# Laying the graph network's rows ready in DRAM: a turned copy of every new state, batch 1 normalised one stage earlier, and another way between partitions

**Profile.** One profiled execution on the slowest core, in us unless ns is written; L12 is line 12 of the kernel. 1 busy time (PEld: TensorE's weight loads), 2 busy tenths in 40 slices (PEclk: granted clock), 3 DMA queues, 4 the chain that ended last, 5 costly groups with the idle time before them and its releaser, 6 DMA issues. The chain is left out here.

```text
span 1565.2 us, 21018 instructions
## 1 busy us (share of the span) xinstructions
PE 1439.7 (92%) x7333; PEld 1203.6 (77%) x7333; DVE 1019.7 (65%) x2110; ACT 756.5 (48%) x1291; POOL 46.3 (3%) x49
## 2 busy tenths in 40 slices
PE   5899999999888999996899999689999997799994
PEld 4899999999766777775677777567777875678773
DVE  4697877778356777574776665576666647455566
ACT  3899998998333444332244443134444313343331
POOL 0000000000000000000000000000000000000000
PEclk8999999999998999998999999889999998999997
DMA  6002111113043221313322223323221332111121
GB/s 202 28 15 68 54 54 41 54 54 108 15 118 85 68 58 45 87 54 113 84 68 61 66 58 93 108 66 76 58 58 41 87 103 54 54 27 28 27 81 54
DMA packets 107839, 104.55 MB, mean 67 GB/s; under 512 B 40288, under 2 KB 98400, under 8 KB 105696
## 3 DMA queue, kind: packets, MB, share of 16 engines
q1 hardware_dynamic: 107744, 103.33, 23.8%
HBM read 47.72 MB, written 24.12 MB: 46 GB/s over the span
## 5 line engine op out<-in xcount | busy, mean ns | idle before, releaser
L1034 PE MATMUL lower<-adjT_hi,state_hi 128*128 128x512 f32 x768 | 304.9, 397 | 12.8 <-issue 7.1
L1034 PE MATMUL lower<-adjT_hi,state_lo 128*128 128x512 f32 x768 | 304.4, 396 | 0.0
L1059 PE MATMUL upper<-aT_hi,gate_hi 128*128 128x512 f32 x384 | 158.2, 412 | 58.5 <-ACT adj_rows L1193 46.7
L1034 PEld LDWEIGHTS lower<-adjT_hi,state_hi 128*128 128x128 f32 x768 | 144.9, 189 | 49.7 <-issue 13.1
L1034 PEld LDWEIGHTS lower<-adjT_hi,state_lo 128*128 128x128 f32 x768 | 144.8, 189 | 35.6
L1059 PE MATMUL upper<-aT_hi,gate_lo 128*128 128x512 f32 x384 | 156.5, 407 | 0.0
L1059 PE MATMUL upper<-aT_lo,gate_hi 128*128 128x512 f32 x384 | 156.3, 407 | 0.0
L1354 DVE SCALAR_TENSOR_TENSOR reset<-reset,adj_rows 128x512 f32<-128x512 f32 x96 | 64.9, 688 | 138.2 <-ACT reset L1203 138.2
L1159 ACT ACTIVATE aT_hi<-lower 128x512 fp32r<-128x512 f32 x96 | 56.5, 596 | 184.3 <-PE lower L1034 184.3
L1059 PEld LDWEIGHTS upper<-aT_hi,gate_hi 128*128 128x128 f32 x384 | 75.1, 195 | 82.2 <-ACT adj_rows L1193 49.3
L1222 ACT ACTIVATE cand<-lower,bias 128x512 f32<-128x512 f32 x96 | 66.2, 690 | 140.3 <-DVE adj_rows L1383 101.8
(11 more groups left out here) (146 smaller groups left out, 3284.3 us busy)
## 6 DMA issues: line engine op xcount, KB each, us to landing
state_rows<-late_rows SPq DMA_DIRECT2D x368, 64.0 KB, 2.1
state_rows<-x_rows SPq DMA_DIRECT2D x8, 1024.0 KB, 4.8
x_in<-in_x_dram SPq DMA_DIRECT2D x7, 1024.0 KB, 7.3
mixed_rows<-mixed SPq DMA_DIRECT2D x14, 512.0 KB, 3.2
x_rows<-mixed_rows SPq DMA_DIRECT2D x28, 256.0 KB, 4.3
x_rows<-in_x_dram SPq DMA_DIRECT2D x28, 256.0 KB, 4.3
x_rows<-x_rows SPq DMA_DIRECT2D x28, 256.0 KB, 3.2
adj_rows<-late_rows SPq DMA_DIRECT2D x112, 64.0 KB, 2.0
```

The costliest lines, as they stand in the source:

```text
L1034: last = nc.tensor.matmul(lower[q][:, :], w, m, start=(i == 0), stop=(i == len(prods) - 1))
L1059: last = nc.tensor.matmul(bank_, w, m, start=(start and i == 0), stop=(stop and i == len(prods) - 1), skip_group_check=True)
```

**Old kernel.**

- median of 3 runs: 1564.08 us
- profiled execution's own time: 1567.0 us, span 1565.2 us
- mean granted TensorE clock: 0.962
- PE (TensorE matmul) busy: 1439.7 us, 92%
- DVE (VectorE) busy: 1019.7 us, 65%
- ACT (ScalarE) busy: 756.5 us, 48%
- DMA packets, traffic: 107839, 104.55 MB
- state_rows<-late_rows transfers: 368 of 64 KB, 2.1 us each to landing
- adj_rows<-late_rows transfers: 112 of 64 KB, 2.0 us each

**Computes.**

```python
def layer0(x, W, a, beta, mask):                       # attention
    h = einsum('bnc,cf->bnf', x, W)
    e = leaky_relu(s1[:, :, None] + s2[:, None, :]) * mask   # s1, s2: h times the halves of a
    h_prime = einsum('bij,bjf->bif', softmax(e, axis=2), h)
    return elu(h_prime + beta * h)

def layer1(h, adj, ...):                               # gated, three steps
    for _ in range(3):
        a = einsum('nm,bmd->bnd', adj, h)                # in and out matrix are the same
        av = concatenate([a, a], axis=-1)
        z = sigmoid(av @ w3 + h @ u3 + biases)
        r = sigmoid(av @ w4 + h @ u3 + biases)
        hv = tanh(av @ w5 + (r * h) @ u5 + biases)
        h = (1 - z) * h + z * hv
    return h

x = layernorm(x + layer0(x, W, a, beta, adj))
x = layernorm(x + layer1(x, adj, ...))
```

**Patch.** The normalised rows are kept in DRAM twice, as plain rows (x1) and with their 32x32 blocks turned (x1_turned); VectorE turns them when it makes them (turn_rows in the attention stage, unit_turn in the gated one). Batch 1 is joined, normalised, turned and stored in the attention stage as batch 0 is. In the gated stage a new batch's hT is loaded from x1_turned in 8 transfers, batch 0's too, so TensorE no longer turns the first state. The next rows go to state_rows at the start of the turn; a finished state comes back to another tile (landing, where result was), its residual straight to result, which now lies in x_rows. The way between partitions is two transfers to a DRAM tensor (passing) and four back, in the place of 16 between SBUF tiles. VectorE splits new rows ahead of the old batch's residual and norm. The last batch's norm and store run in two halves. VectorE's batch loop in the attention stage and SyncE's loops are written out.

```diff
@@ attention stage, sync @@
+        def store_rows(b, g):
+
+            tiles = slice(g * GROUP, (g + 1) * GROUP)
+            sp.wait_ge(x1_ready, 2 * b + g + 1)
+            sp.dma_start(x1_out[b, :, tiles, :], x1[:, tiles, :]).then_inc(stored[g], 16)
+
+        def store_turned(b, g):
+
+            tiles = slice(g * GROUP, (g + 1) * GROUP)
+            sp.wait_ge(x1_turned_ready, 2 * b + g + 1)
+            sp.dma_start(x1_turned_out[b, :, :, tiles, :], x1_turned[:, g]).then_inc(turned_stored[g], 16)
+
...
@@ attention stage, vector @@
-        def normalise(g):
-
-            dve.wait_ge(rstd_ready, g + 1)
+        def normalise(b, g):
+
+            if b:
+                dve.wait_ge(stored[g], 16 * b)
+            dve.wait_ge(rstd_ready, 2 * b + g + 1)
             for t in range(GROUP):
-                last = nc.vector.tensor_scalar(x1[:, :, g * GROUP + t, :], blocks(mixed[:, g * GROUP + t, :]),
-                                               moments[:, g, t, 0:1], rstd[:, g, t:t + 1], ALU.subtract, ALU.mult)
+                at = g * GROUP + t
+                last = nc.vector.tensor_scalar(x1[:, at, :], mixed[:, at, :], moments[:, g, t, 0:1], rstd[:, g, t:t + 1],
+                                               ALU.subtract, ALU.mult)
             last.then_inc(x1_ready, 1)
+
+        def turn_rows(b, g):
+
+            tiles = slice(g * GROUP, (g + 1) * GROUP)
+            if b:
+                dve.wait_ge(turned_stored[g], 16 * b)
+            dve.wait_ge(x1_ready, 2 * b + g + 1)
+            nc.vector.transpose(x1_turned[:, g], tile_blocks(x1[:, tiles, :])).then_inc(x1_turned_ready, 1)
 
...
-        EARLY = {(0, 4): (join_parts, 0), (0, 6): (join_parts, 1), (1, 0): (join_parts, 2), (1, 1): (normalise, 0), (1, 3): (take_stats, 1), (1, 5): (normalise, 1)}
-        LATE = {(0, 6): (take_stats, 0), (0, 7): (take_moments, 0), (1, 0): (take_variance, 0), (1, 2): (join_parts, 3),
-                (1, 3): (take_moments, 1), (1, 4): (take_variance, 1)}
+        EARLY_AT = {(0, 4): (join_parts, 0), (0, 6): (join_parts, 1), (1, 0): (join_parts, 2), (1, 1): (normalise, 0),
+                    (1, 3): (take_stats, 1), (1, 5): (normalise, 1)}
+        LATE_AT = {(0, 6): (take_stats, 0), (0, 7): (take_moments, 0), (1, 0): (take_variance, 0), (1, 1): (turn_rows, 0),
+                   (1, 2): (join_parts, 3), (1, 3): (take_moments, 1), (1, 4): (take_variance, 1), (1, 5): (turn_rows, 1)}
+        EARLY, LATE = ({(b + at, it): (stage, b, part) for b in range(2) for (at, it), (stage, part) in table.items()}
+                       for table in (EARLY_AT, LATE_AT))
...
-        steps(0, 0, range(NT), True)
...
-        with dve.Fori(1, BATCHES // 2 - 1) as pair:
...
+        for b in range(BATCHES - 1):
+            steps(b, b % 2, range(NT), True)
...
@@ gated stage, sync @@
     z_tanh = adj_rows[:, 4:6, :]
-    result = adj_rows[:, 6:8, :].rearrange("p a (t f) -> p (a t) f", f=FEAT)
-
-
-    last_rows = hT[0].rearrange("p a n -> p (a n)").rearrange("p (k t a) -> p k t a", k=BLOCKS, t=NT)
...
+        def save_unit(b, q):
...
+            sp.wait_ge(x1_ready, unit(b, q) + 1)
+            sp.dma_start(x1[b, :, quarter(q), :], unit_x[w]).then_inc(x1_saved[w], 16)
+            sp.wait_ge(unit_turned, unit(b, q) + 1)
+            sp.dma_start(x1_turned[b, :, :, quarter(q), :], unit_turned_rows[w]).then_inc(turned_saved[w], 16)
...
+        def bring_back(n, to):
+
+            for c in range(HALVES):
+                js = slice(2 * c, 2 * c + 2)
+                sp.wait_ge(state_turned, 4 * n - 2 + 2 * c)
+                sp.dma_start(passing[:, :, js, :].rearrange("k p j n -> p k j n"), turned_blocks[:, :, js, :]).then_inc(passed, 16)
+            sp.wait_ge(passed, 32 * n)
+            for j in range(ROWS):
+                src = passing[:, :, j, :].rearrange("k (i b) n -> b (k i) n", b=SUB)
+                dst = to[SUB * j:SUB * (j + 1), :, :, :].rearrange("b k i n -> b (k i) n")
+                sp.dma_start(dst, src).then_inc(back_loaded, 16)
...
-        def bring_back(n):
-
-            known(4 * n + 4, 4 * n - 2, 4 * n)
...
-            for j in range(ROWS):
-                if j % 2 == 0:
-                    sp.wait_ge(state_turned, 4 * n - 4 + j + 2)
-                for i in range(ROWS):
-                    src = turned[SUB * i:SUB * (i + 1), :, :, :].rearrange("p (k j) t a -> p k j (t a)", k=KC)[:, :, j, :]
-                    dst = rows[SUB * j:SUB * (j + 1), :, :, :].rearrange("p (k i) t a -> p k i (t a)", k=KC)[:, :, i, :]
-                    sp.dma_start(dst, src).then_inc(back_loaded, 16)
-
...
         def set_state(s, b):
 
-            sp.wait_ge(rows_turned, KC * b)
-            for j in range(ROWS):
-                for i in range(ROWS):
-                    src = turned[SUB * j:SUB * (j + 1), :, :, :].rearrange("p (k i) t b -> p k i (t b)", k=KC)[:, :, i, :]
-                    sp.dma_start(hT[s][SUB * i:SUB * (i + 1), :, j * FEAT:(j + 1) * FEAT], src).then_inc(hT_loaded, 16)
+            src = x1_turned[b].rearrange("(j a) (k i) t b -> k i a j (t b)", a=SUB, i=ROWS)
+            for i in range(ROWS):
+                for k in range(KC):
+                    sp.dma_start(hT[s][SUB * i:SUB * (i + 1), k, :].rearrange("a (j n) -> a j n", j=ROWS), src[k, i]).then_inc(hT_loaded[s], 16)
...
+            b, coming = finished(pair, j), next_batch(pair, j)
+            changing = j in (0, TURNS - 1) and coming < BATCHES
+            if changing:
+                load_rows(n, coming)
+                if n == 0:
+                    sp.wait_ge(adj_free, 1)
+                    set_state(0, 0)
+                else:
+                    sp.wait_ge(state_turned, 4 * n)
+                set_state((j + 1) % 2, coming)
+            if b is not None and b >= 0:
+                load_residual(b)
+                if b:
+                    sp.wait_ge(y_ready, 4 * b)
+                bring_back(n, landed_rows)
+            elif n:
+                sp.wait_ge(h_lo_ready, 4 * n + 4)
+                bring_back(n, rows_blocks)
+            for b_, q in units_of(pair, j):
+                save_unit(b_, q)
+            if b is not None and b >= 0:
+                store(b)
+            if j < TURNS - 1:
+                if j == 0 and pair and units_of(pair, 1):
+                    sp.wait_ge(stored, 16 * (b + 1))
+                for b_, q in units_of(pair, j + 1):
                     load_unit(b_, q)
-            if first:
-                set_state(1, 1)
...
@@ gated stage, tensor @@
-            def turn_first():
-
-                for q, (c, k) in enumerate(PIECES):
-                    for t in range(PER_BANK):
-                        dst = upper[q][:, t * P:(t + 1) * P]
-                        nc.tensor.matmul(dst, h_hi[:, c * PER_BANK + t, chunk(k)], ident_r[:, :], start=(t == 0), stop=False,
-                                         skip_group_check=True)
-                        last = nc.tensor.matmul(dst, h_lo[:, c * PER_BANK + t, chunk(k)], ident_r[:, :], start=False, stop=True,
-                                                skip_group_check=True)
-                    last.then_inc(first_turned, 1)
-
...
@@ gated stage, scalar @@
+                act.wait_ge(hT_loaded[0], 128)
+                for c in range(HALVES):
+                    next_state_hi(n, 0, c)
+            for b, q in units:
+                elu_exp(b, q)
             neighbours_hi(n, 1)
             if inner:
                 state_hi(n)
+            elif not last:
+                rows_hi(n, coming)
             update(n, 0)
             if inner:
                 act.wait_ge(hT_ready, 4 * n)
+            elif not last:
+                act.wait_ge(hT_loaded[s], 128 * (pair + 1 if j == 0 else pair + 2))
+            if not last:
                 next_state_hi(n, s, 0)
-            elif not last and not first:
-                rows_hi(n, next_batch(pair, j))
             update(n, 1)
-            exp_unit(2)
-            exp_unit(3)
...
@@ gated stage, vector @@
+        def unit_turn(b, q):
+
+            dve.wait_ge(x1_ready, unit(b, q) + 1)
+            nc.vector.transpose(unit_turned_rows[q % 2], tile_blocks(unit_x[q % 2])).then_inc(unit_turned, 1)
...
+            neighbours_lo(n, 0)
+            if first:
+                for c in range(HALVES):
+                    for o in range(KC):
+                        dve.wait_ge(hT_hi_ready, 2 * c + o + 1)
+                        nc.vector.tensor_tensor(hT_lo[:, o, half(c)], hT[0][:, o, half(c)], f32(hT_hi[:, o, half(c)]),
+                                                ALU.subtract).then_inc(hT_lo_ready, 1)
             part(join_parts, 0)
-            neighbours_lo(n, 0)
             part(unit_stats, 0)
             part(join_parts, 1)
-            if first:
-                first_state_lo()
             neighbours_lo(n, 1)
             part(unit_scale, 0)
             part(unit_stats, 1)
+            if inner:
+                state_lo(n)
+            elif not last:
```

(165 more changed lines are left out.)

354 lines of the change are left out of this document (137 added, 217 removed).

**Forecast.** The prediction took TensorE to bound the gated stage almost everywhere, except at changeovers. 1564 - 72 - 20 + 4 + 6 gave 1482 us, and the tail brought it to 1478 us, range 1455 to 1508.

**Effect.** New time over old: 0.9773, so faster.

With the change the kernel takes 1528.59 us (median of 4 runs, 1527.69 to 1534.1) against 1565.09 us before, measured in the same session: a ratio of 0.9773, 95% interval 0.9747 to 0.9799. The forecast was 1478 us in a range of 1455 to 1508. The direction was right; the gain of 36.5 us is less than half of the 86 us that were forecast.

A forecast was written before the change was run, and what follows sets the result against it.

The forecast's parts named there:

- a changeover then looks to TensorE like any other turn: Gated stage, where one batch replaces another: 104 missing matmuls at 0.231 us, 24 us per pair, three pairs, 72 us less.
- the rows are wanted only after the neighbour matmuls, so it stays off the path: State's passage through DRAM in every gated turn: some microseconds of latency, claimed not to delay the kernel.
- The strongest way to the slower side: DRAM passage late in most of 23 turns, holding ScalarE before z's tanh 5 us each: 115 us, about 1590 us; slower 0.03.
- The first changeover, 20 us less: First changeover loses batch 1's normalising, TensorE's 32 turning matmuls and most of its stall: estimated 20 us less.
- Batch 1's norm in the attention stage, 4 us lost: Batch 1's normalising and turned rows join attention, where VectorE was already busy 37.22 of 40 us: estimated 4 us lost.
- VectorE splits first, 1 us in each of six, 6 us: In changeovers VectorE's subtraction for new rows precedes residual and norm, ahead of the reset gate: 6 us lost in all.
- The tail in two halves gives a little back: Kernel's end, last batch's norm and store in two halves: a small gain, taking the sum from 1482 to 1478 us.

**Why the prediction was right about the sign and wrong about the size.**

**The main cause.** The change frees the next batch's rows from the finished batch's, and that works. But in the turns in which a batch is finished and the next takes its slot (changeovers, three pairs of them) SyncE issues the old batch's 1 MB residual just before the two writes that carry the finished state to DRAM. In one such turn the write lands after 10.36 us (8.1 to 10.6 us in the six) in place of 4.60 with the residual out of its way. VectorE's add of state and residual then starts 27.8 us after the turn's first aT_hi (the high part of its first neighbour sum, by which a turn's start is read) in place of 21.5, after VectorE stood idle for 12.9 us, and it stands ahead of the reset gate that TensorE needs. TensorE waits 32.6 us in 6 waits for it, and with the granted clock at 0.91 to 0.95 in the 40 us stretches around the first two of them the three pairs take 55.9 us more than as many plain turns of 43.0 us. With the residual's load alone moved to the start of the turn the kernel took 1477.8 us in place of 1528.6, TensorE's wait was 0.9 us, and the pairs lost 4.2 us. That is the whole of the 50.6 us by which the forecast was missed. It takes the residual and the DRAM passage together: with the residual left where it is and the old 16 transfers in the place of the passage, the kernel took 1486.5 us.

**The step that failed: "a changeover then looks to TensorE like any other turn", 72 us less.** The three pairs had lost 76.5 us before, and the change gave back 20.6 us of it. The forecast followed the incoming batch, whose rows and turned copy are ready in DRAM, and took it that the finished state could land at leisure. The finished state has a deadline too, set by VectorE's order: its add and norm stand ahead of the reset gate. With add, norm and scale put behind it, and every transfer as late as before, TensorE's wait for the reset gate's result (reset_lo) fell to 1.8 us and the pairs' loss from 55.9 to 16.1 us; the kernel took 1506.3 us, as its last turn and the tail became 15.7 us longer.

**The step on DRAM, "the rows are wanted only after the neighbour matmuls, so it stays off the path"**, held where it was thought of and not where it mattered. The plain turns take 43.0 us before and after, with the passage in 16 of them; the write there lands after 2.7 us. The strongest way to the slower side, a late passage that holds ScalarE for 5 us in most turns, did not come. In the six changeovers the same passage stands behind other transfers, and there it costs: the 42 us between 1528.6 and 1486.5 us.

The Trainium skill, in "DMA: Bandwidth & Descriptors", section "Queues, rings and completion order", says that each DMA engine consumes the descriptors of a ring in ring order. The write behind the residual, 10.36 us against 4.60 us without it, agrees.

**A microsecond late costs more than one.** In the second turn of the third pair the add started 21.0 us into the turn with the residual moved and 26.3 us with the change, and the turn grew from 43.5 to 51.2 us, about 1.5 us for each. Most of the part beyond the wait is the clock. In the second turn of the first pair, 13.5 us too long, TensorE waits 7.0 us for reset_lo and 2.8 us before the next turn; 3.7 us are left. In the 4 us behind each of the two waits it did 10 and 11 matmuls at a granted clock of 0.53 and 0.60; in the 4 us behind the wait of 0.9 us that stands at the second place with the residual moved it did 17 at 1.00:

```profile
716.95:720.95 4.00, 4.00 (x10) 3.18 (x11) 3.73 (x10) 1.41 (x3) 0.00 (x0) 0.53 0.12 41
730.13:734.13 4.00, 4.00 (x11) 3.18 (x12) 3.83 (x7) 0.06 (x1) 0.00 (x0) 0.60 0.39 139
...
711.47:715.47 4.00, 4.00 (x17) 3.27 (x18) 3.83 (x7) 1.73 (x3) 0.00 (x0) 1.00 0.91 320
```

The columns are stretch, length, busy time and count of TensorE's matmuls, its weight loads, VectorE, ScalarE and GpSimd, then granted clock, DMA share and GB/s. The 13 missing matmuls at 0.231 us are 3.0 of the 3.7 us.

**The first changeover, 20 us less**, was right: turns 0 and 1 took 86.0 us in place of 107.7, as long as two plain turns.

**Batch 1's norm in the attention stage, 4 us lost**, was right for the stage, but the loss was made up right behind it. TensorE lost matmuls there: 303 and 292 in the two stretches from 80 to 160 us where there had been 308 and 318, with VectorE busy for 38.06 and 39.18 us. That is 31 matmuls, some 4 us at the 0.126 us of a full stretch. The stage's last matmuls ended 4.0 us later, and then TensorE stood 1.78 us before the gated stage in place of 4.86. Before the change:

```profile
402.04 1.06 PE L371 MATMUL upper<-identity,adj_rows 128*128 128x128 f32 x8 [0.87 <-DVE adj_rest L669]
407.96 0.79 PE L1034 MATMUL lower<-adjT_hi,state_hi 128*128 128x512 f32 x1 [4.86 <-issue]
```

and after it:

```profile
406.03 1.06 PE L391 MATMUL upper<-identity,adj_rows 128*128 128x128 f32 x8 [0.80 <-DVE adj_rest L700]
408.87 0.49 PE L1057 MATMUL lower<-adjT_hi,state_hi 128*128 128x512 f32 x1 [1.78 <-issue]
```

From 400 to 413 us the granted clock was 0.74 before and 1.00 after, and the first turn's aT_hi came at 412.9 us against 413.3. What the longer wait was for, the profile doesn't show.

**"VectorE splits first, 1 us in each of six, 6 us"** was too high, and no run shows it by itself. With the residual moved the first turn of each pair took 43.0 us, no loss at all, and the three second turns together lost 4.2 us, in which about 2 us of waits at the end of TensorE's loop body are counted.

**"The tail in two halves gives a little back", 4 us**, had the wrong sign: it cost 4.7 us. From the last turn's first aT_hi to the end took 69.1 us in place of 64.4. The first add of the last batch did come earlier, 47.2 us into the turn in place of 51.8, but the output store then ran at about 90 GB/s from 1515 to 1527 us, where it had run at about 340 GB/s for 3.3 us. The DMA rows of the last stretch, before (1555 to 1566 us), each figure a fortieth of it (GB/s):

```profile
DMA  0000000000000000000000299999999998000000
GB/s 0 0 0 0 0 0 0 0 0 0 0 0 0 0 0 0 0 0 0 0 0 0 74 354 324 354 317 369 320 354 343 350 343 298 15 0 0 0 0 0
```

and after (1505 to 1528 us):

```profile
DMA  0000100000000000122222222222222222222100
GB/s 16 0 0 0 28 0 0 0 0 0 0 0 0 0 0 0 18 45 82 75 98 82 91 94 73 89 78 87 94 94 91 96 96 96 96 100 93 55 0 0
```

The first line is the busy share of the 16 DMA engines in tenths: 9 before, 2 after, so the store no longer keeps all of them at work. The new store writes in an order whose outermost dimension has 4 elements. The Trainium skill, in "DMA: Bandwidth & Descriptors", section "Rules for kernel authors", says that an outermost dimension of fewer than 16 confines a transfer to at most that many engines; a share of 2 tenths is 3 to 4 of 16 and agrees. The 8 loads of the last batch's residual have such an order too: they moved at about 96 GB/s from about 1494 us on, where the store of 1 MB ahead of them had run at about 340, and the last batch's first add still waited 2.8 us for them. Another order wasn't tried, so this cause is read from the trace and not shown by a run.

With the residual's load moved, the sum of the forecast comes out: 1477.8 us against 1478. It describes that kernel, and partly by luck: for the split ahead of the reset gate and for the attention stage it counted 10 us of loss together, of which about 4 came, and for the tail a gain of 4 us, where 4.5 were lost.

**What to carry to other kernels.**

When a change frees the incoming side of a hand-over, follow the outgoing side as well: list, in the queue's own order, what is issued in front of each transfer that an engine will stand before, and the bytes of it. A load whose data were ready long ago belongs at the start of the turn; six such loads of a megabyte, each issued half a microsecond before a critical write, cost this kernel 51 us. And ask of every piece of off-path work in an in-order engine what stands behind it: lateness there is free up to a slack (about 21 us here) and costs more than its own length beyond.

**What the runs showed of the hardware.**

- A 512 KB write to DRAM lands after 2.7 us in a plain turn, 4.60 us behind 8 loads of 128 KB, and 10.36 us behind those and a 1 MB load, all issued on one queue.
- The last output store of 1 MB took 3.3 us at about 340 GB/s before; after, split in 8 with an outermost dimension of 4, over two queues, it ran for some 12 us at about 90 GB/s with a busy share of 2 tenths.
- TensorE's granted clock was 0.91, 0.92 and 0.95 in three stretches of 40 us with idle spells of 5.6, 7.0 and 2.8 us; with the idle time gone it stood at 1.00 in the same stretches. In the 4 us right behind a spell of 7.0 us it was 0.53, behind one of 2.8 us 0.60, behind one of 0.9 us 1.00.
